# Evicting the V projection on ScalarE, with a fourth weight stream buffer

## The edit

V is evicted by ScalarE in place of VectorE, with the same layout. The weight stream has a fourth buffer, in a part of SBUF that is otherwise unused until the output projection; the transposition of the attention weights at the start, which stages through the same buffers, rotates over four as well.

```diff
     wstream = [BF[:, 21120 + i * 2048: 21120 + (i + 1) * 2048]
-               for i in range(3)]
+               for i in range(3)] + [BF[:, 72832:74880]]
...
-    wst_cons = [0, 0, 0]
+    wst_cons = [0, 0, 0, 0]
...
     for u, (w, t) in enumerate(units):
-        cb_ = u % 3
+        cb_ = u % 4
...
         for pi, p in enumerate(("q", "k", "v")):
-            ename = "vector" if p == "v" else "scalar"
+            ename = "scalar"
             for h in range(H):
                 gi = pi * H + h
-                rbuf = gi % 3
+                rbuf = gi % 4
...
                     srcp = ps[bank][:].rearrange("p (g s) -> p g s", g=64)
-                    ve([(T, mm_done)],
-                       lambda e, d=dst, s=srcp: e.tensor_copy(d, s), V)
+                    se([(T, mm_done)],
+                       lambda e, d=dst, s=srcp: e.activation(d, s, ACT.Copy),
+                       C)
                 bank_free[bank] = [(ECTR[ename], ECTR[ename].n)]
                 emit_prep_step()
```

## What the kernel has to compute

```python
def _quantize(w):
    gamma = jnp.mean(jnp.abs(w))
    return jnp.clip(jnp.round(w / (gamma + EPS)), -1.0, 1.0)

def attn(x, wq, wk, wv, wo):
    q = (x @ wq.T).reshape(bs, seqlen, H, HD)
    k = (x @ wk.T).reshape(bs, seqlen, H, HD)
    v = (x @ wv.T).reshape(bs, seqlen, H, HD)
    scores = jnp.einsum('bshd,bstd->bsht', q * HD ** (-0.5), k)
    attn = jax.nn.softmax(scores, axis=-1)
    out = jnp.einsum('bsht,bstd->bshd', attn, v)
    out = out.transpose(0, 2, 1, 3).reshape(bs, seqlen, H * HD)
    return out @ wo.T

def ffn(x, w1, w2, w3):
    hidden = jax.nn.sigmoid(x @ _quantize(w1).T) * (x @ _quantize(w2).T)
    return hidden @ _quantize(w3).T

x = x + _layernorm(attn(_layernorm(x), wq, wk, wv, wo))
x = x + _layernorm(ffn(_layernorm(x), w1, w2, w3))
```

## The kernel as it stood

| | before |
|---|---|
| timed, median of 2 runs | 10387.11 us (10237.3 to 10536.93) |
| profiled execution, its own time | 9918.88 us |
| profiled execution, span of its slowest core | 9917.3 us |
| TensorE busy | 6593.7 us (66%) |
| VectorE busy | 2611.1 us (26%) |
| ScalarE busy | 1880.1 us (19%) |
| projections (L631): first to last matmul | 555.0 to 4071.7 us |
| quantizing (L454): first to last transpose | 1466.8 to 3673.1 us |
| granted TensorE clock, mean of the eight cores | 0.83 |

### Profiler output for the unedited kernel

How to read it: one execution, slowest core, us unless ns; L and a number is a source line. 1 busy time by engine, 2 the same in 40 slices (tenths; PEclk the granted TensorE clock), 3 DMA queues, 4 the chain that set the end, 5 groups by cost and what they waited for, 6 DMA issues and landing times.

```text
span 9917.3 us, 102625 instructions; the slowest of 8 cores (9853.3 to 9917.3 us)
## 1 busy us (share of the span) xinstructions
PE 6593.7 (66%) x30924; PEld 3014.3 (30%) x30924; DVE 2611.1 (26%) x3820; ACT 1880.1 (19%) x3683; POOL 410.4 (4%) x764
## 2 busy tenths in 40 slices
PE   2353637373746466668688688588677778687796
PEld 1121213132323233323233233233333333233342
DVE  1146553434334333220210210211111211202111
ACT  2321233332415143110100100101101101101000
POOL 0000000000000000000000000000000000000000
PEclk9996868585857677789899899799888889898898
DMA  7786856374646443334344344344354344343443
GB/s 214 205 255 210 275 178 196 110 217 128 194 133 190 131 146 113 92 116 149 117 146 146 114 145 151 106 157 132 117 157 130 123 147 136 129 151 120 151 149 119
DMA packets 725710, 1510.76 MB, mean 152 GB/s; under 512 B 316336, under 2 KB 418992, under 8 KB 704688
## 3 DMA queue, kind: packets, MB, share of 16 engines
q1 hardware_dynamic: 300464, 772.17, 24.4%
q10 hardware_dynamic: 340864, 421.61, 13.5%
q0 software_dynamic: 83840, 310.43, 10.9%
HBM read 1283.75 MB, written 203.42 MB: 150 GB/s over the span
## 4 chain that ended last, share of the span: by engine, by line
PE 50%; DMA 19%; DVE 15%; ACT 8%; issue 6%; ACTq 1%; DVEq 1%; SPq 0%; POOLq 0%
PE ps L1042 13%; PE ps L986 12%; PE ps L995 11%; PE ps L631 8%; DMA bfar<-woT 5%; DMA f32ar<-w 4%; PE ps L885 2%; DVE bfar L442 2%; DVE f32ar L368 2%; DMA w1T<-bfar 2%; DVE f32ar L273 1%; ACT bfar L717 1%; ACT bfar L463 1%; PE ps L454 1%; DMA bfar<-w3T 1%
## 5 line engine op out<-in xcount | busy, mean ns | idle before, releaser
L1042 PE MATMUL ps<-bfar 128*128 128x512 bf16 x5632 | 1293.7, 394 | 586.8 <-DMA bfar<-w3T 586.8
L631 PE MATMUL ps<-bfar 128*128 128x512 bf16 x6144 | 1567.4, 417 | 172.8 <-DMA bfar<-wT_q 72.9
L986 PE MATMUL ps<-bfar 128*128 128x512 bf16 x5632 | 1289.5, 383 | 223.9 <-ACT f32ar L1005 218.7
L995 PE MATMUL ps<-bfar 128*128 128x512 bf16 x5632 | 1274.6, 379 | 8.7 <-DMA bfar<-w2T 8.7
L1042 PEld LDWEIGHTS ps<-bfar 128*128 128x128 bf16 x5632 | 566.8, 101 | 1310.4 <-issue 695.3
L631 PEld LDWEIGHTS ps<-bfar 128*128 128x128 bf16 x6144 | 638.4, 106 | 1011.1 <-issue 464.6
L986 PEld LDWEIGHTS ps<-bfar 128*128 128x128 bf16 x5632 | 554.1, 99 | 904.2 <-issue 252.6
L1011 DVE TENSOR_TENSOR bfar<-ps,f32ar 128x512 bf16<-128x512 f32 x352 | 243.5, 692 | 2139.0 <-PE ps L995 2117.5
L995 PEld LDWEIGHTS ps<-bfar 128*128 128x128 bf16 x5632 | 551.0, 98 | 675.9 <-issue 14.1
L885 PE MATMUL ps<-bfar 128*128 128x512 bf16 x2048 | 560.5, 423 | 277.6 <-DMA bfar<-woT 228.0
L1005 ACT ACTIVATE f32ar<-ps 128x512 f32<-128x512 f32 x352 | 210.1, 597 | 2106.6 <-PE ps L986 2105.9
(11 more groups left out here) (103 smaller groups left out, 3964.2 us busy)
## 6 DMA issues: line engine op xcount, KB each, us to landing
bfar<-w1T SPq DMA_DIRECT2D x352, 512.0 KB, 3.8
bfar<-w2T SPq DMA_DIRECT2D x352, 512.0 KB, 3.8
f32ar<-w POOLq DMA_DIRECT2D x316, 512.0 KB, 5.6
bfar<-w3T ACTq DMA_DIRECT2D x192, 512.0 KB
bfar<-w3T SPq DMA_DIRECT2D x160, 512.0 KB, 3.7
bfar<-wT_q SPq DMA_DIRECT2D x128, 512.0 KB, 5.9
bfar<-wT_k SPq DMA_DIRECT2D x128, 512.0 KB, 6.1
bfar<-wT_v SPq DMA_DIRECT2D x128, 512.0 KB, 3.6
```

What stands on the lines that cost most here:

```text
L631: e.matmul(ps[b][:], wl[:, Dc * 128:(Dc + 1) * 128], lt[:, Dc * 512:(Dc + 1) * 512], start=(Dc == 0), stop=(Dc == 15)),
L986: lambda e, b=b1, s1=s1, lt=lt, Dc=Dc: e.matmul(ps[b][:], wpool[s1][:, Dc * 128:(Dc + 1) * 128], lt[:, Dc * 512:(Dc + 1) * 512], start=(Dc ...
L995: lambda e, b=b2, s2=s2, lt=lt, Dc=Dc: e.matmul(ps[b][:], wpool[s2][:, Dc * 128:(Dc + 1) * 128], lt[:, Dc * 512:(Dc + 1) * 512], start=(Dc ...
L1042: posb=posb: e.matmul(ps[b][:], hid[:, cc * 512 + posb * 128: cc * 512 + (posb + 1) * 128], wpool[sl][:, ccl * 512:(ccl + 1) * 512], start ...
```

## Expected

TensorE's path was taken to bound the kernel: 323 us saved in V heads, less 30 us for transfers, about 295 us; from the timed median of 10387 us about 10090. Predicted 10080 us, range 9640 to 10260.

## Timing with the edit

The edit saved 3.1% of the run time.

| | before | after |
|---|---|---|
| timed, median | 10270.43 us (10 runs, 9918.26 to 10536.93) | 9901.96 us (12 runs, 9602.55 to 10236.04) |
| ratio to the kernel before | | 0.9689 (95% interval 0.9631 to 0.9746) |
| profiled execution, its own time | 9918.88 us | 9825.79 us |
| median span of cores 4 to 7 in the profiled execution | 9891.4 us | 9607.5 us |
| cores 4 to 7, granted TensorE clock | 0.828 | 0.841 |

The change makes the kernel 3.1% faster. A block's length is the time from its first Q eviction to that of the next.

What follows compares the result with a forecast made beforehand.

Steps and rivals of the forecast that it cites:

- the order of work on VectorE: V heads of quantizing blocks: eviction waits for matmuls ahead of quantizing, so TensorE idles 3.37 us; ScalarE eviction lets VectorE quantize ahead.
- The clock follows: V heads, granted clock 0.66 against 0.96 in K heads: the full saving of up to 323 us needs the clock to rise.
- 64 heads at 5.05 us, 323 us before anything is taken off: V heads followed by quantizing: each saves up to 5.05 us on TensorE's path, 323 us for 64.
- 30 us off for the transfers: V heads: 30 us deducted, because the K stretch already has transfers at 0.84 and V heads would ask for the same.
- The sum of about 295 us: Whole kernel: net saving forecast from the V heads after the deduction for transfers, about 295 us.
- The fourth stream buffer counted as nothing: Weight stream: the added buffer was given no gain, since transfers are not late in the V heads.
- The blocks that only sum weights, and the last ones: Blocks other than the quantizing ones: they should stay as they were, with no gain or loss.
- The way that the prediction feared to a slower time: ScalarE's eviction behind waiting stores and loads: V heads stay 10 us, summing blocks lose some 100 us, near 10490 us; slower, chance 0.05.

## Afterwards

### Why the prediction was right

The prediction held in its direction, in its size and in its cause. It forecast about 295 us less; the median core became 284 us faster in the profiles (9891.4 to 9607.5 us on cores 4 to 7) and 295 us in a run of both kernels on one chip (9889.3 to 9594.3 us).

- **The main cause is the order of work on VectorE, and it is shown.** In the four blocks that quantize feed-forward weights, the eviction of a V head stood on VectorE ahead of the two quantizing operations. It had to wait for the head's matmuls, so these operations could not start before the matmuls ended, and TensorE then stood idle some 3.3 us in each of 64 heads. With the eviction on ScalarE, TensorE's waits for a quantized tile fell from 128 to 64 (419.6 to 207.0 us on core 6), and a V head of these blocks from 9.85 to 5.12 us on average (cores 4 to 7). With the eviction left on VectorE, but the quantizing emitted ahead of it, the median core took 9643.8 us; with the eviction on ScalarE 9643.0 us; before, 9929.8 us. So the gain needs no other engine, only another order: VectorE's load and its eviction of 0.69 us against ScalarE's 0.60 us were not the cost.

- **The clock follows: right, and it is over half.** The estimate took a K head (5.15 us, granted clock 0.96) as the pattern of a V head (10.2 us, clock 0.66), which put wait and clock into one figure. When the wait was kept and TensorE was fed through it with 14 matmuls that nobody reads, the granted clock of the V stretch rose from 0.66 (partly at 1.2 GHz, partly at 2.4 GHz) to 1.00 (2.4 GHz throughout), the sixteen matmuls took 3.62 us in place of 6.04, and the median core became 152.8 us faster (9929.8 to 9777.0 us). What was left of the gain, 134 us up to the 9643.0 us, is the wait itself, less what the V heads wait for transfers at their new pace. The Trainium skill's page "TensorE: Matmul & The Clock Gate", in its section "Why this matters for your kernels", advises against long idle gaps between bursts of matmuls, because they send the array back to half its rate; the trace agrees, since matmuls of about 6.04 us followed most of the gaps of 3.37 us, and filling the gap brought them to 3.62 us.

- **64 heads at 5.05 us, 323 us before anything is taken off: right.** The 5.05 us came from one stretch of each kind, 10.2 us less 5.15 us. Over the four blocks a V head took 9.85 us and a K head 4.65 us before (means of cores 4 to 7), a difference of 5.20 us or 333 us in 64 heads: both stretches were slower than the mean, and the two errors nearly cancel.

- **30 us off for the transfers: right in size.** The prediction took this off because a V head at the pace of a K head would ask for as many transfers. Against the K heads of before, at 4.65 us, the V heads of the kernel after take 5.12 us, 0.47 us more, which is 30 us in 64 heads. At the new pace the transfers in a V stretch fill a share of 0.91, where they filled 0.42. ScalarE's copies wait longer for earlier stores to land (148.4 to 292.1 us on core 6), and TensorE waits 61 us more for those copies; a V head that waits for nothing takes 3.90 us. That the transfers alone make up the 30 us is not shown: no run changed them by themselves.

- **The sum of about 295 us: right.** The V heads gained 4.73 us each, 302 us in 64. The Q and K heads of the same blocks became slower by 0.16 and 0.09 us each, 16 us in all, which the prediction left out. The four blocks together became 280 us shorter (means of cores 4 to 7), the span of the median core 284 us.

- **The fourth stream buffer counted as nothing: right.** With the buffer alone the median core took 9926.1 us against 9929.8 us; without it, but with V on ScalarE, 9588.3 us against the whole change's 9594.3 us. The Trainium skill's page "Perfetto Trace Analysis", section "Optimization Strategy", says that the same gap repeating on the engine that should be busy can mean too little room for the next tile, such as too few buffers. Here the gap repeated in 64 V heads and a buffer left it as it was (still 128 waits with those of the V transposes, 422.6 us); what stood ahead of it in VectorE's queue was the reason.

- **The blocks that only sum weights, and the last ones: unchanged, as forecast.** The two summing blocks took 887 us together before and 885 us after (means of cores 4 to 7), the first block behind the quantizing 325 and 324 us (core 6). The way that the prediction feared to a slower time is there: ScalarE's V evictions wait until VectorE's sums are done (107.8 us in 24 waits on core 6 that end with line 371), because every second load for the sums is issued from ScalarE's queue and waits there for its buffer. But these blocks lost nothing by it, where that rival priced 100 us.

- **The time: inside the range, below the likeliest value, and the level is in part luck.** The forecast of 10080 us (the sum itself gave 10090) started from a median of 10387 us for the kernel before, from two runs. Over ten runs that median is 10270 us, and the median after is 9902 us. Single executions scatter by some 620 us (9918 to 10537 us before, 9603 to 10236 us after), so the level says little about the reasoning and the ratio says more: 0.970 was forecast (10080 over 10387), 0.969 measured.

### What to carry to other kernels

Where an engine evicts and also prepares the next work, look at what stands behind the eviction in its queue: an operation that needs nothing from the matmuls should not be emitted behind one that waits for them. Its price is read from TensorE's waits, count times length, and from the granted clock of that stretch against one without the wait; here the clock about doubled the price. To move the operation to another engine and to change the order on the same engine were worth the same, so try the order first when the other engine is needed elsewhere.

The kernel after still has 64 such waits, 207.0 us on core 6: in the V transposes, too, VectorE's eviction is emitted ahead of the quantizing. No run changed that order, so what it would be worth is open.

### What the runs showed of the hardware

Useless matmuls in a wait made this kernel faster: 14 per head, 896 in all, were expected to save about 160 us and took 152.8 us off the median core. A gap of 3.37 us before the matmuls cost, in most heads, another 2.4 us in the matmuls that followed it (6.04 us in place of 3.62), and with the gap filled the stretch was granted the full clock throughout (1.00 over 100 us).
